# Scatters of the last expert stage: no wait for one another, and a second spare output row

## What was changed

The scatter no longer waits for the scatter of the other buffer. In its place `prepare` and `prepare_put` wait for the scatter that last used the same buffer's index list, before they overwrite that list. Two scatters can then be in flight. Padded slots of odd tiles get the row NTOK + 1: a second list of rows, `row_odd`, is made by one VectorE instruction in the last stage's tables (it adds 1 where the row is NTOK or more), and the output tensor has one more spare row.

```diff
--- before.py
+++ after.py
@@ -260,6 +260,7 @@
         share_of = sb("share_of", [SLOT, max_tiles(*MOE[2]) + AHEAD])
         row_put = [sb(f"row_put{u}", [SLOT, 1], I32) for u in range(2)]
         row_of = sb("row_of", [SLOT, TMAX + AHEAD], I32)
+        row_odd = sb("row_odd", [SLOT, max_tiles(*MOE[2]) + AHEAD], I32)
         row_next = [sb(f"row_next{u}", [SLOT, 1], I32) for u in range(2)]
         ropeP = sb("ropeP", [TR, TR])
         negh = sb("negh", [128, 32])
@@ -575,6 +576,9 @@
                         dve.tensor_scalar(exp_of[:, 0:T1], ps[0:1, 0, 32:32 + T1], float(self.run - 1), None, ALU.min).then_inc(self.tables_made, 1)
                 dve.wait_ge(self.listed_ps, 1)
                 dve.tensor_scalar(row_of[:, 0:T1], ps[0:SLOT, 2, 0:T1], float(NTOK), None, ALU.add).then_inc(self.listed, 1)
+                if self.r == 2:
+                    dve.wait_ge(self.listed, 1)
+                    dve.scalar_tensor_tensor(row_odd[:, 0:T1], row_of[:, 0:T1], float(NTOK), row_of[:, 0:T1], ALU.is_ge, ALU.add).then_inc(self.listed, 1)
 
 
             def weights_of_rows(self, dve, ch):
@@ -1505,14 +1509,17 @@
             def _(pool):
                 last = before_last(pool)
 
-                def prepare(t, u, gathered):
+                def prepare(t, u, gathered, stored=None):
 
                     hold(pool, x_in[1 - u], gathered * 16)
-                    pool.tensor_copy(row_put[u][:, :], row_of[:, ds(t, 1)])
+                    if stored is not None:
+                        hold(pool, y_out[u], stored * 16)
+                    pool.tensor_copy(row_put[u][:, :], (row_of, row_odd)[u][:, ds(t, 1)])
                     pool.tensor_copy(row_next[1 - u][:, :], row_of[:, ds(t + AHEAD + 1, 1)]).then_inc(rows_copied, 1)
 
                 def prepare_put(t, u):
-                    pool.tensor_copy(row_put[u][:, :], row_of[:, ds(t, 1)]).then_inc(rows_copied, 1)
+                    hold(pool, y_out[u], last * 16)
+                    pool.tensor_copy(row_put[u][:, :], (row_of, row_odd)[u][:, ds(t, 1)]).then_inc(rows_copied, 1)
 
                 def next_rows(t, u, index):
                     hold(pool, x_ps, t + 3)
@@ -1525,12 +1532,11 @@
                     hold(pool, pool_step, t + 1)
                     pool.tensor_tensor(rs[u], rs[u], negh[0:SLOT, 0:1], ALU.pow).then_inc(scaled, 1)
 
-                def store_rows(t, u, index, earlier=None):
+                def store_rows(t, u, index):
                     hold(pool, y_made, t + 1)
-                    if earlier is not None:
-                        hold(pool, y_out[1 - u], earlier * 16)
                     pool.indirect_dma_start(out, bass.IndirectOffsetOnAxis(index, 0), yo[u][:, :], None).then_inc(y_out[u], 16)
 
+                hold(pool, route.listed, 2)
                 for t in range(2, AHEAD):
                     hold(pool, x_ps, t - 1)
                     hold(pool, x_kept, t - 1)
@@ -1547,16 +1553,16 @@
                         t = i * 2 + u
                         hold(pool, rows_copied, t + 1)
                         next_rows(t, u, row_next[u][:, 0:1])
-                        store_rows(t - 1, 1 - u, row_put[1 - u][:, 0:1], i)
-                        prepare(t, u, i + 2 + u)
+                        store_rows(t - 1, 1 - u, row_put[1 - u][:, 0:1])
+                        prepare(t, u, i + 2 + u, i)
                         scale(t, u)
                 hold(pool, rows_copied, last * 2 + 1)
-                store_rows(last * 2 - 1, 1, row_put[1][:, 0:1], last)
+                store_rows(last * 2 - 1, 1, row_put[1][:, 0:1])
                 for u in range(2):
                     prepare_put(last * 2 + u, u)
                     scale(last * 2 + u, u)
                     hold(pool, rows_copied, last * 2 + u + 2)
-                    store_rows(last * 2 + u, u, row_put[u][:, 0:1], last + u)
+                    store_rows(last * 2 + u, u, row_put[u][:, 0:1])
                 for u in range(2):
                     hold(pool, x_in[u], last * 16 + 32)
                     hold(pool, y_out[u], last * 16 + 16)
@@ -2735,7 +2741,7 @@
     nc = bacc.Bacc("TRN2", target_bir_lowering=False, num_devices=1)
     d = {k: nc.dram_tensor(k, v.shape, mybir.dt.from_np(v.dtype), kind="ExternalInput").ap()
          for k, v in arrays.items()}
-    out = nc.dram_tensor("out", [NTOK + 1, D], F32, kind="ExternalOutput").ap()
+    out = nc.dram_tensor("out", [NTOK + 2, D], F32, kind="ExternalOutput").ap()
     build(nc, d, out)
     r = run_bass_kernel_spmd(nc, [arrays], core_ids=[0])
     return r.results[0]["out"][:NTOK].reshape(B, L, D)
```

## What the kernel has to compute

```python
logits = x @ router_w
probs = softmax(logits)
p, e_idx = max(probs), argmax(probs)
mask = one_hot(e_idx, 8)
combine = mask * p[:, None]
for each expert e:
    out += combine[:, e, None] * (relu(x @ wi[e]) @ wo[e])
h = layernorm(h + out)      # over the 192 features
```

## Where the time went without the edit

| what | value |
|---|---|
| three runs | 1112.8 us median (1111.37 to 1114.66) |
| the profiled execution | 1107.79 us, span 1106.0 us |
| scatters from `yo` | 18, of which 17 by `row_put`; 2.5 / 4.5 / 5.4 us to landing (least, median, most) |
| one indirect DMA's issue on GpSimd | 1.00 us |
| stretch 1024.4 to 1080.4 us | TensorE busy 51.52 of 56.00 us, at a granted clock of 1.00; DMA busy share 0.86, 265 GB/s |
| stretch 1001.0 to 1020.0 us | TensorE busy 19.00 of 19.00 us; DMA busy share 0.75, 254 GB/s |

### One profiled run, no edit

The page is one execution under the profiler, slowest core; times in us unless marked ns, Lnnn a source line. Parts: engine busy times, 40 slices in busy tenths (PEclk is TensorE's granted clock), DMA queues, the critical chain, the costliest instruction groups (busy, mean ns, idle before and its releaser), DMA issues. The chain is left out here.

```text
span 1106.0 us, 25100 instructions
## 1 busy us (share of the span) xinstructions
PE 929.1 (84%) x8723; PEld 823.7 (74%) x8723; DVE 432.6 (39%) x1283; ACT 400.8 (36%) x1027; POOL 367.9 (33%) x594
## 2 busy tenths in 40 slices
PE   7973999999999469999973998889999999539983
PEld 6963888888898368888863997767777777429873
DVE  3665011111110234455445111346777866562222
ACT  1221444444443144556631442324443442113331
POOL 0436111111111353334111221245655543214653
PEclk9975999999999777999975999989999999759998
DMA  8743788888788350000003796000000000018882
GB/s 252 194 108 94 259 273 264 272 274 279 266 276 268 93 192 22 18 24 18 8 8 91 251 287 205 9 7 6 12 12 12 12 7 7 6 42 276 267 254 93
DMA packets 60237, 147.04 MB, mean 133 GB/s; under 512 B 15354, under 2 KB 35718, under 8 KB 54856
## 3 DMA queue, kind: packets, MB, share of 16 engines
q1 hardware_dynamic: 52504, 132.61, 37.6%
q0 software_dynamic: 6912, 13.06, 4.2%
q10 hardware_dynamic: 752, 0.43, 0.1%
HBM read 129.87 MB, written 16.20 MB: 132 GB/s over the span
## 5 line engine op out<-in xcount | busy, mean ns | idle before, releaser
L1098 PE MATMUL ps<-hid,wB 128*128 128x128 f32 x1216 | 146.2, 279 | 10.4 <-ACT hid L1151 10.4
L1098 PEld LDWEIGHTS ps<-hid,wB 128*128 128x128 f32 x1216 | 140.6, 194 | 16.0 <-ACT hid L1151 15.7
L1010 PE MATMUL ps<-xT,wA 128*128 128x128 f32 x712 | 95.7, 283 | 0.5 <-ACT xT L1144 0.5
L1010 PEld LDWEIGHTS ps<-xT,wA 128*128 128x128 f32 x712 | 91.3, 199 | 1.0 <-ACT xT L1144 0.9
L656 POOL COPY row_next<-row_of 128x1 int32 x50 | 9.1, 182 | 224.6 <-PE ps L1004 224.6
L1157 ACT ACTIVATE hid<-ps,bias 128x128 f32<-128x128 f32 x152 | 43.4, 369 | 100.6 <-PE ps L1098 100.6
L421 POOL DMA_INDIRECT xin<-h_rows,row_next x64 | 64.2, 1003 | 45.6 <-POOL row_next L656 37.8
L1151 ACT ACTIVATE hid<-ps,bias 128x128 f32<-128x128 f32 x152 | 43.5, 368 | 53.2 <-DMA bias<-e_d 39.9
L1195 DVE SCALAR_TENSOR_TENSOR zT<-ps,wC,zhi 64x128 f32<-64x128 f32 x38 | 13.0, 343 | 125.5 <-ACT zhi L1162 125.5
L1015 PE MATMUL ps<-xT,wA 64*128 64x128 f32 x712 | 61.4, 301 | 0.0
L1192 DVE COPY yo<-ps 128x192 f32<-128x192 f32 x38 | 13.6, 358 | 119.1 <-PE ps L1116 119.1
(11 more groups left out here) (348 smaller groups left out, 2082.2 us busy)
## 6 DMA issues: line engine op xcount, KB each, us to landing
wB<-e_b SPq DMA_DIRECT2D x38, 1024.0 KB, 5.2
wA<-e_a SPq DMA_DIRECT2D x36, 576.0 KB, 4.6
wB<-e_b SPq DMA_DIRECT2D x34, 576.0 KB, 5.0
wA<-e_a SPq DMA_DIRECT2D x39, 384.0 KB, 5.0
wC<-e_c SPq DMA_DIRECT2D x38, 224.5 KB
slots_out<-common SPq DMA_DIRECT2D x7, 768.0 KB, 5.6
slots_out<-yo SPq DMA_DIRECT2D x54, 96.0 KB, 4.7
h_rows<-H SPq DMA_DIRECT2D x24, 147.0 KB
```

What stands on the lines that cost most here:

```text
L1010: pe.matmul(out_of(m), w[:, m * 128:(m + 1) * 128], x[:, 0, :], start=(m < 2), stop=False, skip_group_check=True)
L1098: mm = pe.matmul(h2_at(m), w2[:, k, m * 128:(m + 1) * 128], hid[u][:, k, :], start=(k == 0 and m == 0), stop=(k == 3), skip_group_check=True)
```

## Timing with the edit

New time over old: 0.9952, so close to no change.

In 20 runs of each, side by side, the changed kernel takes 1108.1 us in the median and the kernel before 1113.5 us; the ratio is 0.9952, 95% interval 0.9932 to 0.9972. That is 5.3 us less (0.0048 x 1113.5), between 3.1 and 7.6 us. Single runs of one kernel lie up to 21 us apart (1107.9 to 1128.7 before, 1100.4 to 1115.6 after), so the profiled executions can't be compared by their spans: the one after is longer, 1107.9 us against 1106.0.

A forecast was written before the change was run, and what follows sets the result against it. Scatter waits were taken to bound the last expert stage, then buffer reuse after two tiles. Twelve tiles saving 6.1 us plus about 0.5 us at the last scatter give about 6.6 off 1112.8: 1106.2 us, range 1102.5 to 1110.5.

The forecast's parts named there:

- the wait of each scatter for the landing of the one before: Last expert stage, sixth tile on: this chain of stores paces twelve tiles at 5.46 us each; the change removes GpSimd's wait.
- the reuse of the buffer after two tiles: Last expert stage, after the change: 9.72 us for two tiles, 4.86 each, taken as 4.95; twelve tiles save 6.1 us.
- the time from the issue of a scatter until its buffer is free: Second half of the last stage's buffer loop: 5.24 us, read from an early tile where no scatter waited yet.
- The rival that the prediction named: Last stage: transfers in flight stretch store to free buffer to 7.2 us, 5.84 per tile, about 1117 us; slower 0.04.
- The end: Last scatter, held behind its predecessor until 1097.01 before the change, starts about 0.5 us sooner.
- What was to cost nothing: Added VectorE instruction and new wait ahead of the index copies fall into time in which their engines wait anyway.

## Looking back

### Why the prediction was right, and which term was off

It forecast 6.6 us less, 1106.2 us in a range of 1102.5 to 1110.5, and faster with 0.84. Measured were 5.3 us less (ratio 0.9952, interval 0.9932 to 0.9972) and a median of 1108.1 us. In what follows a finish step is VectorE's first step on a finished tile, which writes the buffer that is scattered later, and the pace is the distance of these steps from tile 3 to tile 15, by twelve.

**The main cause: the wait of each scatter for the landing of the one before.** This was forecast, and it is shown. With that wait alone put back into the changed kernel, the time was that of the kernel before (ratio 1.0003, 0.9976 to 1.0030) and the tiles came 5.44 us apart, as they did before the change (5.46), against 5.12 and 5.09 in two profiles of the changed kernel. Before, GpSimd lost 16.9 us in ten waits for the landing of a scatter, and since the next scatter left late, the tile two on could be written late too. With the wait gone a scatter is issued 4.3 to 4.4 us after its finish step instead of 5.9 (means of tiles 3 to 13). The paces, one profile or two of each kernel, carry this more firmly than the whole times: twelve further runs of the changed kernel gave a ratio of 0.9972 (0.9942 to 1.0002), which overlaps with the 1.0003.

**What took over: the reuse of the buffer after two tiles.** The prediction named this loop: the first finish step of a tile, the issue of its scatter, the landing, the finish step of the tile two on. It is what is left: VectorE still waits 24.0 us for landings, in ten waits. When the first finish step got a buffer of its own, and GpSimd copied the index list just before the scatter, all waits for a scatter's landing vanished and the pace went to 4.84 us; the ratio to the kernel before was then 0.9944 (0.9914 to 0.9974), no better than the changed kernel's by an amount that shows, since the last tile waited longer for its weights and gave the gain back.

**The term that was mis-sized: the time from the issue of a scatter until its buffer is free.** The prediction read 5.24 us from one early tile and added 0.09 us per tile for busier transfers, 4.95 in all. Over the tiles 3 to 13, the mean from issue to the finish two tiles on is 5.79 us in both profiles of the changed kernel (in each, two of these eleven finish steps waited for TensorE and not for the landing); the first half of the loop, finish to issue, is 4.34 and 4.39 us, near the 4.48 read. (4.34 + 5.79) / 2 = 5.07 us, where 4.95 was forecast. The twelve tiles took 65.5 us before and 61.5 and 61.1 in the two profiles of the changed kernel, so they brought 4.0 and 4.4 us instead of 6.1.

The early tile was not a poor sample of the kernel before: DMA was busy 0.87 of the time from its scatter's issue to the finish step two tiles on (the last figures of the line below are granted clock, DMA share and GB/s), and the mean of tiles 3 to 13 before the change is 5.14 us, even less than the 5.24 read.

```profile
...
1024.40:1029.70 5.30, 5.30 (x47) 5.04 (x46) 1.44 (x6) 2.10 (x6) 3.19 (x6) 1.00 0.87 269
...
```

The change itself makes the scatters land later: from issue to landing, the mean of tiles 3 to 13 is 4.8 us before and 5.3 us in both profiles of the changed kernel. The transfers leave closer together now. Before, the scatter was held back and left 2.0 to 3.2 us after a gather (tiles 4 to 13); now it leaves 1.4 us after one. Take the scatters ahead of which a weight load was issued by 0.1 to 0.4 us. With the gather 2.7 and 2.8 us ahead they landed after 4.5 us (wait put back) and 5.0 us (before); with the gather 1.4 us ahead, seven of them in the changed kernel, after 5.0 to 6.2 us. Each landed 0.2 to 0.3 us behind that weight load, which was later itself. That this crowding is the cause is read from these times; no run changes the distance alone.

The rival that the prediction named, a store slowed by what is in flight beside it, did come true in part: single scatters of the changed kernel took up to 6.4 and 6.9 us to land in its two profiles, against 5.4 before (but 6.3 with the wait put back), and up to 6.7 and 7.2 us from issue to the finish two tiles on. In the mean it stayed at 5.79, far from the 7.2 us that would have made the kernel slower.

What a slow scatter needs is the traffic of the weights beside it; its place behind a gather alone does not make it slow. With the loop's weight loads cut to a ninth of their bytes, the median landing was 2.5 us in place of 5.2, with a gather 1.4 us ahead in both, the pace was TensorE's 4.68 us and the time 0.9928 of before. At full weights, in the kernel with the wait put back, two scatters with a gather equally far ahead landed after 4.5 and 2.7 us, and the weight load before them had 4.2 and 2.2 us to go. How much a near gather adds beside full weights is not separated.

The Trainium skill, in "DMA: Bandwidth & Descriptors", under "Latency and other measured facts", gives 0.2 us on average and 2 us at high load for an access to HBM, the device memory, and says that this round trip is the dominant part of a transfer's fixed cost. The trace agrees in direction: the same 96 KB scatter (128 rows of 192 numbers of 4 bytes) lands 2.7 us later with the weights beside it. That is more than the 1.8 us between those two figures; how much of it is memory and how much the shared DMA engines, no run here separates.

**The end.** The last scatter no longer waits for its predecessor; 0.5 us was forecast. From the last finish step to the end of the span it is 13.7 us before, 13.0 and 13.1 in the two profiles of the changed kernel, and 13.7 again with the wait put back: 0.6 to 0.7 us, forecast in the right size.

**What the sum left out.** From the list of rows, the last thing that the change does not touch, to the end of the span, in us:

| stretch | before | changed | changed, again | wait put back |
|---|---|---|---|---|
| list of rows to finish step of tile 0 | 17.67 | 18.92 | 17.92 | 17.66 |
| tile 0 to tile 3 | 14.11 | 14.11 | 14.15 | 15.06 |
| tile 3 to tile 15 | 65.52 | 61.48 | 61.09 | 65.29 |
| tile 15 to tile 17 | 6.87 | 7.02 | 8.66 | 6.92 |
| tile 17 to the end | 13.67 | 12.99 | 13.06 | 13.65 |
| sum | 117.84 | 114.52 | 114.88 | 118.58 |

The prediction put the first stretch and the last two tiles at no change. In one profile of the changed kernel the first was 1.3 us longer, in the other the last two tiles 1.8 us, where the scatter of tile 14 took 6.9 us to land and tile 16 waited for it; why the first stretch was longer stays open. So the profiles show 3.0 to 3.3 us against the kernel before, and 3.7 to 4.1 against the one with the wait put back. The runs gave 5.3 us, between 3.1 and 7.6. That the total came so near the 6.6 forecast is not explained by these traces, and may in part be luck.

**What was to cost nothing.** The VectorE instruction for the second list (0.18 us), and the wait ahead of the index copies, were forecast to fall into idle time. With both kept and the scatter wait put back, the ratio was 1.0003, so nothing above the interval of 0.3%, some 3 us, can be charged to them; the table shows the first stretch of that kernel, which holds the instruction, as long as before (17.66 and 17.67 us).

### What to carry to other kernels

When two engines wait for the same landing, taking away one wait moves the limit only to the loop that is left; work out that loop's length, from issue to landing, before the change. Then ask what a transfer will be issued beside once the wait is gone: here no stretch of the kernel before showed the later landing (5.14 us in the mean from issue to free buffer, 5.79 after), since only without the wait do gather, weight load and scatter leave so close together. If a buffer's wait is the limit, put the wait as late as possible: give the early steps a buffer of their own, and let only the step that fills the outgoing buffer wait. Here that took the pace from 5.1 to 4.84 us, but not the whole time below the changed kernel's by an amount that shows. So look next at the last tile, whose loads may be requested too late for a faster loop.

### What was not expected

The unchanged parts differ by several microseconds between the profiled executions: the last stage's list of rows was made at 988.2 us before, 986.9 with the wait put back, 993.4 and 993.6 in two profiles of the changed kernel, 994.9 with the extra buffer, and 995.3 with light weights. That is more than the change is worth, and it hides it in a pair of profiles. It goes with the executions that were profiled: those of the kernel before and of the one with the wait put back took 1107.8 and 1107.3 us, 5.7 and 4.7 us less than the medians of their kernels (1113.5 and 1112.0), and those with the extra buffer and with light weights 4.3 and 3.6 us more. The mean pace inside the stage repeated to 0.03 us in the one kernel that was profiled twice.

In the kernel with the extra buffer the last twelve matmuls took 3.09 us, where such a group takes 2.2 us otherwise. TensorE had been idle 2.32 us, and the granted clock of the stretch 1092 to 1096 us was 0.60, so part of it ran at the lower of the two levels, 1.2 and 2.4 GHz. That is 0.9 us of what this kernel lost in its last tile. After 1.95 us of idle time in the changed kernel the same group ran at 1.00, in 2.19 us, and after 2.80 us in its second profile too. So the length of the idle time alone does not tell when the clock falls; why it fell in the one profile stays open. The extra buffer's kernel, then the changed kernel's second profile:

```profile
...
1092.00:1096.00 4.00, 2.80 (x12) 2.29 (x10) 1.21 (x5) 0.00 (x0) 1.29 (x2) 0.60 0.07 25
...
```

```profile
...
1092.14 2.19 PE L1422 MATMUL ps<-wB,hid 128*128 128x192 f32 x12 [2.80 <-issue]
...
1092.00:1096.00 4.00, 2.19 (x12) 1.92 (x12) 1.85 (x7) 0.00 (x0) 0.98 (x3) 1.00 0.05 17
...
```
